# Tied attention: the scores of two units in one run over four row groups, in banks shared with the turned weights

### What is the reference?

```python
def _L1_attn_ref(x, weight):          # x: 32 x 69 x 256, already normalised
    nh, hs = 16, 16
    y = x.reshape(b, t, nh, hs).transpose(0, 2, 1, 3)
    scores = jnp.einsum('bhtk,bhsk->bhts', y, y) / math.sqrt(hs)
    attn = jax.nn.softmax(scores, axis=-1)
    o = jnp.einsum('bhts,bsc->bhtc', attn, x)
    o = o.transpose(0, 2, 1, 3).reshape(b, t, nh * c)
    return o @ weight                 # 4096 x 256
```

### Which lines change?

The scores of one pair of samples are computed for all four row groups of TensorE at once, that is for two units (u and u + 2), in one run of eight matmuls into banks 0 to 3. The turned weights now use banks 0 and 1, so a turn waits until the exponentials have read them. There are four runs of scores in a quad (units 2, 3, 6 and 7), and each stands behind `weigh` 0 and before part 1 of `times_w`; between `turn` and part 0 no scores are left. ScalarE takes two exponentials behind each run, after the copy of the values. Sums, reciprocals and the normalisation stay one unit at a time; a table says which buffer holds which unit and how many exponentials must be done.

```diff
--- before.py
+++ after.py
@@ -1255,24 +1255,28 @@
         y2 = sb("ta_y2", [NT, 2, D])
         s_st2, s_mv2, s_ve2, s_rs2, s_y2, s_mx, s_z2 = (
             sem(f"s_ta_next_{n}") for n in ("stats", "mv", "vareps", "rstd", "y", "max", "zeroed"))
-        sc = k.ps[:, 0:2, :]
-        tb = k.ps[:, 2:4, :]
+        sc = k.ps[:, 0:4, :]
+        tb = k.ps[:, 0:2, :]
         vb = k.ps[:, 4:6, :]
         wb = [k.bank[6], k.bank[7]]
         QUADS = NB // 4
         LAST = QUADS - 1
         zero = lambda n: isinstance(n, int) and n == 0
 
-        def later(Q, u, d):
-
-            if u + d < 8:
-                return Q, u + d
-            if isinstance(Q, int) and Q == LAST:
-                return None
-            return Q + 1, u + d - 8
-
         def unit(Q, u):
             return Q * 8 + u
+
+        PLACE = (0, 2, 1, 3, 4, 6, 5, 7)
+        EB = (0, 2, 1, 3, 0, 1, 2, 3)
+
+        def done(Q, u):
+
+            return Q * 8 + (PLACE[u] + 1)
+
+        def following(Q, u, nxt):
+            if u < 7:
+                return Q, u + 1
+            return (Q + 1, 0) if nxt else None
 
         def all_quads(eng, quad):
 
@@ -1305,30 +1309,31 @@
                         x = pe.transpose(vb[0:NT, 0, o:o + 128], wT[:, e, t:t + NT], k.ident[:])
                 x.then_inc(s_B, 1)
 
-            def scores(Q, u):
-                g, p = u // 2, u % 2
-                n = unit(Q, u)
+            def scores(Q, m, p):
                 pe.wait_ge(s_yd, Q * 2 + (p + 1))
-                if not zero(n):
-                    pe.wait_ge(s_exp, n)
                 for j in range(2):
                     t = NT * (2 * p + j)
-                    for r in range(2):
-                        rows = slice(64 * (g % 2) + 32 * r, 64 * (g % 2) + 32 * r + 32)
+                    for r in range(4):
+                        rows = slice(32 * r, 32 * r + 32)
                         x = pe.matmul(sc[0:NT, r, W2T * j:W2T * j + W2T].rearrange("p (e t) -> p e t", e=2),
-                                      yT[rows, g // 2, t:t + NT], yd[rows, g // 2, :, t:t + NT],
-                                      start=True, stop=True)
+                                      yT[rows, m, t:t + NT], yd[rows, m, :, t:t + NT], start=True, stop=True)
                 x.then_inc(s_S, 1)
 
             def turn(Q, u):
                 n = unit(Q, u)
+                if u in (0, 4):
+                    pe.wait_ge(s_exp, done(Q, u + 3))
+                if u == 3:
+                    pe.wait_ge(s_exp, done(Q, 6))
+                if u == 7 and not (isinstance(Q, int) and Q == LAST):
+                    pe.wait_ge(s_exp, done(Q + 1, 2))
                 pe.wait_ge(s_nrm, n + 1)
                 if not zero(n):
                     pe.wait_ge(s_al, n)
                 for j in range(2):
                     for h in range(4):
                         o = W2T * j + CW * (h // 2) + NT * (h % 2)
-                        x = pe.transpose(tb[0:NT, j, NT * h:NT * h + NT], eb[u % 4][:, o:o + NT],
+                        x = pe.transpose(tb[0:NT, j, NT * h:NT * h + NT], eb[EB[u]][:, o:o + NT],
                                          k.ident[0:NT, 0:NT])
                 x.then_inc(s_T, 1)
 
@@ -1376,9 +1381,6 @@
                     fr = nxt and u in (5, 6)
                     bk = not first and u in (2, 3)
                     turn(Q, u)
-                    n2 = later(Q, u, 2)
-                    if n2:
-                        scores(*n2)
                     if fr or bk:
                         pe.wait_ge(s_ol, n * 2)
                     if fr:
@@ -1395,6 +1397,10 @@
                     if bk:
                         pe.wait_ge(s_add, Q * 2 + (u - 3))
                     weigh(Q, u, 0)
+                    if u in (2, 3):
+                        scores(Q, 1, u - 2)
+                    if nxt and u in (6, 7):
+                        scores(Q + 1, 0, u - 6)
                     if w:
                         times_w(Q, u, 1)
                     weigh(Q, u, 1)
@@ -1402,8 +1408,9 @@
             front(0, 0)
             pe.wait_ge(s_yT, 1)
             front(0, 1)
-            scores(0, 0)
-            scores(0, 1)
+            scores(0, 0, 0)
+            pe.wait_ge(s_exp, 2)
+            scores(0, 0, 1)
             all_quads(pe, quad)
             for u in range(2):
                 for part in range(2):
@@ -1448,10 +1455,11 @@
                     act.wait_ge(s_av, Q * 16 + (2 * p - 2))
                 copy(xh[:, 2 * p:2 * p + 2, :], xn[p][:]).then_inc(s_xh, 1)
 
-            def exps(Q, u):
-                act.wait_ge(s_S, unit(Q, u) + 1)
-                act.activation(eb[u % 4][:].rearrange("p (c t) -> p c t", c=2), sc[0:NT, :, 0:CW], ACT.Exp,
-                               scale=HD ** -0.5).then_inc(s_exp, 1)
+            def exps(Q, m, p):
+                act.wait_ge(s_S, Q * 4 + (2 * m + p + 1))
+                for a in range(2):
+                    act.activation(eb[EB[4 * m + 2 * a + p]][:].rearrange("p (c t) -> p c t", c=2),
+                                   sc[0:NT, 2 * a:2 * a + 2, 0:CW], ACT.Exp, scale=HD ** -0.5).then_inc(s_exp, 1)
 
             def turned(Q, u):
                 act.wait_ge(s_T, unit(Q, u) + 1)
@@ -1472,9 +1480,6 @@
             def quad(Q, first, nxt):
                 for u in range(8):
                     turned(Q, u)
-                    n2 = later(Q, u, 2)
-                    if n2:
-                        exps(*n2)
                     if nxt and u in (5, 6):
                         turned_tokens(Q + 1, u - 5)
                     if nxt and u == 7:
@@ -1482,6 +1487,10 @@
                     if not first and u == 0:
                         x_high(Q, 1)
                     values(Q, u, 0)
+                    if u in (2, 3):
+                        exps(Q, 1, u - 2)
+                    if nxt and u in (6, 7):
+                        exps(Q + 1, 0, u - 6)
                     if not first and u in (6, 7):
                         next_y(Q - 1, u - 6)
                     if nxt and u in (3, 5):
@@ -1494,8 +1503,8 @@
                 norm_x(0, p)
                 turned_tokens(0, p)
                 x_high(0, p)
-            exps(0, 0)
-            exps(0, 1)
+            exps(0, 0, 0)
+            exps(0, 0, 1)
             all_quads(act, quad)
             product(LAST, 0)
             product(LAST, 1)
@@ -1536,12 +1545,12 @@
                 dve.scalar_tensor_tensor(nm[:], mv[:, :, 0], -1.0, rs[:], ALU.mult, ALU.mult).then_inc(s_nm, 1)
 
             def sums(Q, u):
-                n = unit(Q, u)
-                dve.wait_ge(s_exp, n + 1)
-                dve.tensor_reduce(sm[u % 4][:], eb[u % 4][:].rearrange("p (h t) -> p h t", h=8), X,
+                n, e = unit(Q, u) + 1, EB[u]
+                dve.wait_ge(s_exp, done(Q, u))
+                dve.tensor_reduce(sm[e][:], eb[e][:].rearrange("p (h t) -> p h t", h=8), X,
                                   ALU.add).then_inc(s_sum, 1)
-                dve.wait_ge(s_sum, n + 1)
-                dve.reciprocal(rc[u % 4][:], sm[u % 4][:]).then_inc(s_rc, 1)
+                dve.wait_ge(s_sum, n)
+                dve.reciprocal(rc[e][:], sm[e][:]).then_inc(s_rc, 1)
 
             def turned(Q, u):
                 dve.wait_ge(s_ah, unit(Q, u) + 1)
@@ -1597,9 +1606,9 @@
             def quad(Q, first, nxt):
                 for u in range(8):
                     turned(Q, u)
-                    n1 = later(Q, u, 1)
                     if not first and u in (2, 3):
                         add(Q - 1, u - 2)
+                    n1 = following(Q, u, nxt)
                     if n1:
                         sums(*n1)
                     if nxt and u in (3, 5):
@@ -1678,13 +1687,13 @@
 
             def norm(Q, u):
                 pool.wait_ge(s_rc, unit(Q, u) + 1)
-                e = eb[u % 4][:].rearrange("p (h t) -> p h t", h=8)
-                pool.tensor_tensor(e, e, rc[u % 4][:].unsqueeze(2).broadcast_to([NT, 8, NT]),
+                e = eb[EB[u]][:].rearrange("p (h t) -> p h t", h=8)
+                pool.tensor_tensor(e, e, rc[EB[u]][:].unsqueeze(2).broadcast_to([NT, 8, NT]),
                                    ALU.mult).then_inc(s_nrm, 1)
 
             def quad(Q, first, nxt):
                 for u in range(8):
-                    n1 = later(Q, u, 1)
+                    n1 = following(Q, u, nxt)
                     if n1:
                         norm(*n1)
                     if nxt and u in (5, 6):
```

### What did one profiled run look like?

How to read it: one execution, slowest core, us unless ns; L and a number is a source line. 1 busy time by engine, 2 the same in 40 slices (tenths; PEclk the granted TensorE clock), 3 DMA queues, 4 the chain that set the end, 5 groups by cost and what they waited for, 6 DMA issues and landing times. The chain is left out here.

```text
span 1210.6 us, 21455 instructions
## 1 busy us (share of the span) xinstructions
PE 915.9 (76%) x7784; PEld 763.3 (63%) x7784; DVE 681.3 (56%) x1560; ACT 454.3 (38%) x847; POOL 415.9 (34%) x395
## 2 busy tenths in 40 slices
PE   0793388888875433999927999999999999907776
PEld 0452277677764332888716999898998999803343
DVE  3409588999874620212224566666666665537865
ACT  0223245455542251111113445445454554317621
POOL 2008444444432464700024344353444432110024
PEclk9976689999985555999965999999999999957767
DMA  9300000000004213545200000000000000000002
GB/s 186 106 1 0 1 2 2 0 0 0 0 1 148 84 38 104 188 153 176 89 19 10 1 11 4 7 10 0 8 0 8 5 1 1 1 0 1 1 24 51
DMA packets 33076, 43.54 MB, mean 36 GB/s; under 512 B 8944, under 2 KB 27394, under 8 KB 33028
## 3 DMA queue, kind: packets, MB, share of 16 engines
q1 hardware_dynamic: 23536, 33.67, 9.4%
q0 software_dynamic: 8256, 8.34, 2.7%
q10 hardware_dynamic: 1236, 0.91, 0.3%
HBM read 34.21 MB, written 9.04 MB: 36 GB/s over the span
## 5 line engine op out<-in xcount | busy, mean ns | idle before, releaser
L1556 DVE TENSOR_TENSOR ta_o_lo<-ps,ta_o_hi 128x552 fp32r<-128x552 f32 x128 | 93.7, 732 | 138.6 <-ACT ta_o_hi L1418 138.6
L1418 ACT ACTIVATE ta_o_hi<-ps 128x552 fp32r<-128x552 f32 x128 | 81.4, 636 | 211.3 <-PE ps L1347 211.3
L1364 PE MATMUL ps<-ta_o_hi,tied_w_hi 128*128 128x276 f32 x512 | 155.1, 303 | 0.4 <-DVE ta_o_lo L1556 0.4
L1366 PE MATMUL ps<-ta_o_hi,tied_w_lo 128*128 128x276 f32 x512 | 148.4, 290 | 0.0
L1365 PE MATMUL ps<-ta_o_lo,tied_w_hi 128*128 128x276 f32 x512 | 148.4, 290 | 0.0
L1682 POOL TENSOR_TENSOR ta_e<-ta_e,ta_rc 69x552 f32<-69x552 f32 x64 | 71.0, 1109 | 157.0 <-DVE ta_rc L1544 156.8
L706 POOL TENSOR_TENSOR at_e<-at_e,at_rc 69x552 f32<-69x552 f32 x64 | 69.5, 1106 | 96.3 <-DVE at_rc L656 96.3
L1364 PEld LDWEIGHTS ps<-ta_o_hi,tied_w_hi 128*128 128x128 f32 x512 | 96.8, 189 | 6.6 <-issue 6.1
L1365 PEld LDWEIGHTS ps<-ta_o_lo,tied_w_hi 128*128 128x128 f32 x512 | 97.1, 190 | 0.0
L1366 PEld LDWEIGHTS ps<-ta_o_hi,tied_w_lo 128*128 128x128 f32 x512 | 96.8, 189 | 0.0
L1345 PE MATMUL ps<-ta_at_hi,ta_xhi 69*128 69x276 f32 x256 | 78.3, 306 | 6.7 <-DVE ta_at_lo L1549 3.8
(11 more groups left out here) (248 smaller groups left out, 2178.5 us busy)
## 6 DMA issues: line engine op xcount, KB each, us to landing
w<-in_L_ffn_W SPq DMA_DIRECT2D x16, 1024.0 KB, 8.0
ex_tied_w<-in_L_attn_weight POOLq DMA_DIRECT2D x4, 1024.0 KB, 9.3
img_hi<-in_x SPq DMA_DIRECT2D x4, 576.0 KB, 11.7
expert_rows<-zero SPq DMA_DIRECT2D x4, 552.0 KB
ex_x<-expert_rows SPq DMA_DIRECT2D x8, 276.0 KB
expert_outputs<-ex_y SPq DMA_DIRECT2D x8, 276.0 KB
img_lo<-in_x SPq DMA_DIRECT2D x2, 576.0 KB, 18.4
out<-H SPq DMA_DIRECT2D x8, 144.0 KB
```

The source lines that it names most:

```text
L1364: pe.matmul(o, w_hi, o_hi, start=(g == 0 and t == 0), stop=False)
L1366: x = pe.matmul(o, w_lo, o_hi, start=False, stop=(g == 3 and t == 7))
L1418: return act.activation(dst, src, ACT.Copy)
L1556: dve.tensor_tensor(r(ol), vb[:, :, 0:CW].rearrange("p j (h t) -> p j h t", h=4), r(oh), ALU.subtract).then_inc(s_ol, 1)
```

### How fast was the old version?

| | before |
|---|---|
| time, median of 3 | 1215.42 us |
| the profiled execution: its time, its span | 1212.33 us, 1210.6 us |
| TensorE matmuls busy | 915.9 us (76%) |
| VectorE busy | 681.3 us (56%) |
| ScalarE busy | 454.3 us (38%) |
| GpSimd busy | 415.9 us (34%) |
| mean granted clock of TensorE | 0.866 |

### What was predicted before the run?

TensorE was taken as almost never idle in the tied attention, its fill covering a ScalarE and VectorE chain. Adding 22 us for runs and 3 for delay, less 3 returned, gave +22 us: 1237 us, range 1224 to 1251.

### What happened to the run time?

Slower: a run takes 2.0% more time than it did.

The changed kernel takes 1239.99 us (median of 4 runs, 1238.91 to 1242.41), against 1215.57 us before (4 runs): a ratio of 1.0204, 95% interval 1.0182 to 1.0227. It is 24.4 us slower. The profiled execution has a span of 1237.7 us (before 1210.6).

A forecast was written before the change was run, and what follows sets the result against it.

The forecast's parts named there:

- The forecast that the chain over ScalarE and VectorE does not get shorter: Between turn and first weigh product: evacuations and subtractions take as long; only about 0.1 us returns per unit without other work.
- The forecast that a run costs 0.7 us: Eight score matmuls in four row groups at the new place: 0.6 us side by side, up to twice that; 0.7 taken.
- The forecast of 32 runs: In the tied attention, scores come back 32 times where little is idle; 32 x 0.7 = 22 us added.
- Some 3 us for the delay of the next layer's normalisation: ScalarE's two exponentials in one go delay normalisation and VectorE in one unit of eight, perhaps 0.5 us; about 3 us altogether.
- Less 3 us for the units without front or back work: Taking scores from behind the turn gives back 0.1 us in each of 32 such units: 3 us less.
- the sum: Whole kernel: 22 us for runs, about 3 us for the delay, less 3 us returned: +22 us; slower had chance 0.86.
- The way to the other side: Chain behind the turned weights quicker without exponentials, waits not exposed: saves 32 x 0.55 us, about 1198 us; faster: chance 0.09.

### Why was the prediction right?

The forecast was 1237 us, 1224 to 1251, for a slower kernel; 1239.99 us was measured, against 1215.57.

**The main cause.** The scores used to stand between the turn of a unit's weights and the first product with the turned weights (the first weigh product), where TensorE has to wait for ScalarE and VectorE in any case. There they were free: with every score matmul left out, the kernel before took 1218.01 us, against 1214.13 for the unchanged one beside it, and in its trace, with the stretches of lower clock taken off, only about 1 us had come back. The change takes this free work away and puts a run of eight score matmuls behind the first weigh product of 30 units, where TensorE has no wait: each adds 0.73 to 0.83 us to the distance from that unit to the next (from the start of VectorE's subtraction of the turned weights to that of the next unit's). The old kernel with nothing changed but the place of its scores and exponentials took 1262.0 us: 46.4 us for 62 insertions, where the change lost 24.4 for 30.

**Halving the matmul time did happen and was worth nothing.** Eight matmuls in four row groups took 0.63 us where four in two groups took 0.62. In TensorE's stream, 62 x 0.76 us were taken out and 30 x 0.84 us put in, 22 us less. It stands idle for what it saved and more: its waits for VectorE's two subtractions grew from 14.2 to 42.7 us between 700 and 1020 us of the trace. The Trainium skill ("TensorE: Matmul & The Clock Gate", section "Part 3: Packing small matmuls — row/col tiling") says that small matmuls in different row groups run concurrently in the array. The trace agrees: twice the matmuls in twice the groups took the same 0.6 us.

**The forecast that the chain over ScalarE and VectorE does not get shorter, so that almost nothing comes back where scores are taken away.** Right. From the turn of a unit 7 to its first weigh product there are 2.85 us before and 2.86 after. The forecast said that 0.1 us comes back in a unit without front or back work and nothing in the others. With all scores left out, such a unit of the old kernel went from 5.90 to 5.84 us and one with front work stayed at 7.16 us.

**The forecast that a run costs 0.7 us.** Right in kind, undersized: 0.84 us in the stream, about 0.8 in the distances. And it is not, as the step had it, the time of the matmuls. With seven of the eight matmuls left out a run still took 0.58 us of the stream, so those seven cost only 0.26 us. Most of the price is paid for breaking the stream of products at all: the first score matmul starts 0.22 us behind the last weigh matmul instead of 0.13, the first product with the big weight waits until the scores have passed, and the second comes 0.24 us behind it instead of 0.13.

**The forecast of 32 runs.** Two of them stand ahead of the first unit; 30 cost something.

**Some 3 us for the delay of the next layer's normalisation.** The delay is there, but it was not added. With all score matmuls of the changed kernel left out and its exponentials kept, the distance from unit 6 to unit 7 stayed at 7.41 us (6.67 before): two exponentials in one go delay VectorE by 0.8 us. In the changed kernel the run holds TensorE up for as long at the same place, and the two delays lie over each other (7.47 us). So at this one place of four in a quad the two exponentials alone would have cost nearly as much as the run does.

**Less 3 us for the units without front or back work.** Too much: the distance from unit 4 to 5 fell by 0.06 us, but that from unit 0 to 1 rose by 0.10.

**What was not in the sum.** Two stretches at half clock in the tied attention, 1.5 us each, in the profiled run. Without them its distances add up to 23.2 us more than before, which is about 30 runs at 0.8 us less 1 us. So that the forecast of +22 us came this close is partly luck: a run taken too cheap was made up for by two runs and a delay too many, and the clock is in the measured time and not in the sum.

**The way to the other side** (the waits stay hidden, 1198 us) did not occur. That TensorE idles behind the turn was tested by the order of the work alone: with some products moved there from behind the scores the changed kernel took 1229.73 us, 10.3 us less, with the same instructions.

Not settled: how the 0.58 us of a run of a single matmul divide between the change of number format, of row count and the wait for the last score matmul. What the shared banks cost in the three other places is nothing that the distances show, but no run took the shared banks or the double exponentials out by themselves. That TensorE's idle time brings on the stretches at half clock is read from a few traces and was not tested by a run of its own. And whether a run over four row groups would win if it could stand in the old place was not tried, since its scores and the turned weights share banks there.

### What carries over to other kernels?

Before saving time in a piece of work, ask what its engine would do in that place without it: take it out entirely and look whether the time falls, and look at the distances in the trace too, since the clock can hide or add some microseconds. Work that hides a wait is free, and should stay where the wait is; making it faster and moving it to a place without slack cost all of its remaining time here. Price an insertion into a dense matmul stream from start to start around it, since for short runs most of the price does not depend on their length.

### What did the runs show of the hardware?

- Row groups: 16 fp32 score instructions (32 rows, 138 columns) over four groups passed in 0.63 us, 8 over two groups in 0.62, and 2 alone in 0.38.
- An interruption of a stream of large products (69 and 128 rows) by a single small fp32 matmul cost 0.58 us, by eight 0.84 us.
- Less work on TensorE made the kernel no faster, and its median slower: without scores the old kernel ran at 1218.01 us against 1214.13 beside it. In its trace the granted clock fell to 0.50 (the 1.2 GHz level) for about 3 us at a time, three times behind the first quad of the tied attention, each time costing 1.5 us. Ahead of one of these stretches TensorE was busy for 1.93 of 3.0 us; its longest wait between 690 and 770 us was 1.8 us. With the scores in place the trace of before shows no such stretch there, with a quarter of them two. These are single traces of each kernel.
